# Attention kernel: one PSUM bank for the weighted values, three for the ring of scores

### What does this kernel compute?

```python
def reference(x, cond_256, ...):
    x = _L0_cond_ref(x, cond_256, ...)   # scaled RMS norm, gated GELU FFN, quantised down projection
    x = _L1_cond_ref(x, cond_256, ...)   # bottleneck adapter with generated weights
    x = _L2_cond_ref(x, cond_256, ...)   # layer norm plus tanh bias
    x = _L3_cond_ref(x, cond_256, ...)   # attention and SwiGLU, as below
    return x
...
        def _attention(x, W_q, W_k, W_v, W_o):
            b, l, dm = x.shape
            d_head = dm // N_HEADS
            scale = sqrt(N_HEADS / dm)
...
            attn = jax.nn.softmax(scale * jnp.einsum('bnqd,bnkd->bnqk', q, k), axis=-1)
            o = jnp.einsum('bnqk,bnkd->bnqd', attn, v)
            o = o.transpose(0, 2, 1, 3).reshape(b, l, dm)
            return o @ W_o.T
...
        x = x + a_alpha * _attention(_ada_rmsnorm(x, t, attn_gamma_w, attn_beta_w), W_q, W_k, W_v, W_o)
        f_alpha = (t @ ffn_alpha_w.T)[:, None, :]
        return x + f_alpha * _swiglu(_ada_rmsnorm(x, t, ffn_gamma_w, ffn_beta_w), gate_w, hidden_w, out_w, out_b)
```

### Which lines change?

The weighted values get one bank, used by every head and by the sum of squares in turn, with one semaphore. The score ring gets the bank that this sets free: three banks instead of two in steps 1 to 7 and in all boundaries, four instead of three in the part ahead of step 0 and in step 0. The transposed ring keeps its banks. Order of work and operations are unchanged; waits that must cover all banks name one key more.

```diff
@@ -1146,14 +1146,16 @@
 def ring_uses():
 
 
     head = [("s" if i == "prep" or g < 2 else "t", (i, g)) for i, gs in HEAD for g in gs]
-    parts = [(None, head, 3)]
+    parts = [(None, head, {"s": 4, "t": 3})]
     for b in range(NB):
-        parts += [(b, step_order(b), 3 if b == 0 else 2), (b, boundary_order(b), 2)]
-    table, latest, count = {}, {"s": -1, "t": -1}, {(r, k): 0 for r in "st" for k in range(3)}
+        few = {"s": 3, "t": 2}
+        parts += [(b, step_order(b), {"s": 4, "t": 3} if b == 0 else few), (b, boundary_order(b), few)]
+    table, latest, count = {}, {"s": -1, "t": -1}, {(r, k): 0 for r in "st" for k in range(4)}
     for b, order, banks in parts:
         for ring, key in order:
-            k = latest[ring] = (latest[ring] + 1) % banks
+            k = latest[ring] = (latest[ring] + 1) % banks[ring]
             table[0 if b is None and key[0] == "prep" else b, key] = ring, k, count[ring, k]
             count[ring, k] += 1
     return table, count
@@ -1216,15 +1218,15 @@
         p_hi, p_lo = split_p[:, 0:2], split_p[:, 2:4]
         halves = split_p
 
-        ps_s = ctx.enter_context(nc.psum_tensor("ps_s", [P, 2, S], F32))
+        ps_s = ctx.enter_context(nc.psum_tensor("ps_s", [P, 3, S], F32))
         ps_t = ctx.enter_context(nc.psum_tensor("ps_t", [P, 2, S], F32))
         ps_f = ctx.enter_context(nc.psum_tensor("ps_f", [P, 2, S], F32))
-        ps_av = ctx.enter_context(nc.psum_tensor("ps_av", [P, 2, S], F32))
-
-        filled = {ring: [sem(f"{ring}_filled{i}") for i in range(3)] for ring in "st"}
-        emptied = {ring: [sem(f"{ring}_emptied{i}") for i in range(3)] for ring in "st"}
+        ps_av = ctx.enter_context(nc.psum_tensor("ps_av", [P, S], F32))
+        filled = {ring: [sem(f"{ring}_filled{i}") for i in range(4)] for ring in "st"}
+        emptied = {ring: [sem(f"{ring}_emptied{i}") for i in range(4)] for ring in "st"}
         f_filled, f_emptied = pair_of("f_filled"), pair_of("f_emptied")
-        av_emptied = pair_of("av_emptied")
+        av_emptied = sem("av_emptied")
         w_in = [sem(f"w_in{i}") for i in range(WRING)]
         presets = sem("presets")
         pattern_step = sem("pattern_step")
@@ -1267,7 +1269,7 @@
         g_lo_done = sem("g_lo_done")
         out_stored = sem("out_stored")
 
-        banks = {"s": [ps_s[:, 0, :], ps_s[:, 1, :], ps_f[:, 0, :]], "t": [ps_t[:, 0, :], ps_t[:, 1, :], ps_f[:, 1, :]]}
+        banks = {"s": [ps_s[:, 0, :], ps_s[:, 1, :], ps_s[:, 2, :], ps_f[:, 0, :]], "t": [ps_t[:, 0, :], ps_t[:, 1, :], ps_f[:, 1, :]]}
 
         def wait_filled(eng, b, key):
             ring, k, before = RING_USES[b, key]
@@ -1303,7 +1305,7 @@
 
         def av_uses(b, h):
 
-            return (9 - h % 2) * b + h // 2
+            return (NH + 1) * b + h
 
         def f_use(n, e):
             return e % 2, (EVENTS // 2) * n + e // 2
@@ -1469,7 +1471,7 @@
                 def add_chunks(n, k):
                     if k == 0:
                         src = xa
-                        wait_all_emptied(pool, n - 1, [("prep", i) for i in (2, 3, 4)])
+                        wait_all_emptied(pool, n - 1, [("prep", i) for i in (1, 2, 3, 4)])
                     else:
                         src = sq
                         pool.wait_ge(sq_done, 2 * (n - 1) + k)
@@ -1636,12 +1638,11 @@
 
                 def weigh(b, h):
 
-                    bank, before = h % 2, av_uses(b, h)
                     pe.wait_ge(p_lo_done, (2 * NH) * b + 2 * h + 2)
-                    if not (isinstance(b, int) and b == 0 and h < 2):
-                        pe.wait_ge(av_emptied[bank], before)
+                    if av_uses(b, h) > 0:
+                        pe.wait_ge(av_emptied, av_uses(b, h))
                     for qb in range(4):
-                        out = ps_av[:, bank, qb * VW:(qb + 1) * VW]
+                        out = ps_av[:, qb * VW:(qb + 1) * VW]
                         cols = slice(qb * P, (qb + 1) * P)
                         for kb in range(4):
                             nc.tensor.matmul(out, p_hi[:, h % 2, kb, cols], v_one[:, kb, h, :],
@@ -1662,15 +1663,15 @@
 
                 def sum_squares(n):
                     pe.wait_ge(sumsq_ready, n + 1)
-                    pe.wait_ge(av_emptied[0], 9 * n + 8)
-                    nc.tensor.matmul(ps_av[:, 0, :], t["ones"][:], sumsq[:], start=True, stop=True)\
+                    pe.wait_ge(av_emptied, av_uses(n, NH))
+                    nc.tensor.matmul(ps_av[:], t["ones"][:], sumsq[:], start=True, stop=True)\
                         .then_inc(sumsq_done, 1)
 
                 def step(b, last):
                     feed = b > 0
                     if b == 1:
-                        for ring in "st":
-                            pe.wait_ge(emptied[ring][2], RING_TOTAL[ring, 2])
+                        for ring, k in (("s", 3), ("t", 2)):
+                            pe.wait_ge(emptied[ring][k], RING_TOTAL[ring, k])
                     if feed:
                         ffn(b, b - 1, 0, FFN_FIRST)
                     pe.wait_ge(stack_in, (16 * 24) * b + 16 * 24)
@@ -1800,8 +1801,7 @@
                     nc.scalar.activation(p_hi[:, h % 2, two, :], prob[:, two, :], ACT.Copy).then_inc(p_hi_done, 1)
 
                 def o_high(b, gp, last):
-                    for h in (HG * gp + 2, HG * gp + 3):
-                        act.wait_ge(av_emptied[h % 2], av_uses(b, h) + 1)
+                    act.wait_ge(av_emptied, av_uses(b, HG * gp + 3) + 1)
                     if gp >= 1:
                         wait_filled(act, b, ("turn_hi", gp - 1))
                     elif not (isinstance(b, int) and b == 0):
@@ -2011,7 +2011,7 @@
                         .then_inc(is_emptied(b, ("s", n)), 1)
 
                 def negative_max(b, gp, last):
-                    wait_all_emptied(dve, b, [("s", 16 * gp + i) for i in (13, 14, 15)])
+                    wait_all_emptied(dve, b, [("s", 16 * gp + i) for i in (12, 13, 14, 15)])
                     if gp >= 1:
                         wait_filled(dve, b, ("row", gp - 1))
                     elif not (isinstance(b, int) and b == 0):
@@ -2026,20 +2026,20 @@
 
                 def normalise(b, h):
 
-                    bank, gp, r = h % 2, h // HG, h % HG
-                    ps = ps_av[:, bank, 0:4 * VW].rearrange("p (q c) -> p q c", q=4)
+                    gp, r = h // HG, h % HG
+                    ps = ps_av[:, 0:4 * VW].rearrange("p (q c) -> p q c", q=4)
                     first = (2 * NH) * b + 2 * h
                     dve.wait_ge(av_done, NH * b + h + 1)
-                    nc.vector.reciprocal(rz[:, bank, :], ps[:, :, 2 * DH]).then_inc(rz_part, 1)
-                    both = ps_av[:, bank, 4 * VW:4 * VW + P].rearrange("p (q d) -> p q d", q=4)
+                    nc.vector.reciprocal(rz[:, h % 2, :], ps[:, :, 2 * DH]).then_inc(rz_part, 1)
+                    both = ps_av[:, 4 * VW:4 * VW + P].rearrange("p (q d) -> p q d", q=4)
                     nc.vector.tensor_reduce(both, ps[:, :, 0:2 * DH].rearrange("p q (u d) -> p q d u", u=2),
                                             AX.X, ALU.add).then_inc(rz_part, 1)
                     dve.wait_ge(rz_part, first + 2)
                     if r == 0 and not (isinstance(b, int) and b == 0 and gp < 2):
                         dve.wait_ge(on_done, GROUPS * b + gp - 1)
                     nc.vector.tensor_tensor(o_nat[:, gp % 2, :, r * DH:(r + 1) * DH], both,
-                                            rz[:, bank, :].unsqueeze(2).broadcast_to((P, 4, DH)), ALU.mult)\
-                        .then_inc(av_emptied[bank], 1)
+                                            rz[:, h % 2, :].unsqueeze(2).broadcast_to((P, 4, DH)), ALU.mult)\
+                        .then_inc(av_emptied, 1)
 
                 def o_low(b, gp, last):
                     dve.wait_ge(on_hi_done, GROUPS * b + gp + 1)
```

More of the change, by code:

```diff
@@ L1845, in f_root @@
                     act.wait_ge(sumsq_done, b + 1)
-                    nc.scalar.activation(rstd[:], ps_av[:, 0, :], ACT.Sqrt, bias=t["eps6"][:], scale=1.0 / D)\
-                        .then_inc(av_emptied[0], 1)
+                    nc.scalar.activation(rstd[:], ps_av[:], ACT.Sqrt, bias=t["eps6"][:], scale=1.0 / D)\
+                        .then_inc(av_emptied, 1)
                 def f_high(n, c):
@@ L1958, in centre @@
                     ps = wait_filled(dve, b, key)
-                    wait_all_emptied(dve, b, [("prep", c) for c in (2, 3, 4)])
+                    wait_all_emptied(dve, b, [("prep", c) for c in (1, 2, 3, 4)])
                     nc.vector.scalar_tensor_tensor(out=xa[:], in0=ps.unsqueeze(1).broadcast_to((P, C, S)),
@@ L2078, in f_inverse @@
                     if half == 0:
-                        dve.wait_ge(av_emptied[0], 9 * b + 9)
+                        dve.wait_ge(av_emptied, av_uses(b + 1, 0))
                     cols = slice(half * S // 2, (half + 1) * S // 2)
```

### Where does the old version spend its time?

How to read it: one execution, slowest core, us unless ns; L and a number is a source line. 1 busy time by engine, 2 the same in 40 slices (tenths; PEclk the granted TensorE clock), 3 DMA queues, 4 the chain that set the end, 5 groups by cost and what they waited for, 6 DMA issues and landing times. The chain is left out here.

```text
span 2889.8 us, 44073 instructions
## 1 busy us (share of the span) xinstructions
PE 2728.4 (94%) x17908; PEld 1340.2 (46%) x17938; DVE 1760.7 (61%) x2448; ACT 1338.4 (46%) x1813; POOL 828.3 (29%) x453
## 2 busy tenths in 40 slices
PE   8999999999998878999989989999999999999999
PEld 4444454444444334445445444444444544544544
DVE  5778778778776574663664565466467366466332
ACT  4333333333332384365366267357446536636521
POOL 0400000000001162354165056046236415605511
PEclk9999999999998878999999999999999999999999
DMA  5544444344774503324422621622432352261232
GB/s 205 182 150 165 145 145 159 124 168 161 227 247 119 153 1 95 110 68 123 137 69 88 168 74 67 175 73 80 132 118 74 109 147 68 72 168 66 67 117 88
DMA packets 181578, 354.23 MB, mean 123 GB/s; under 512 B 46592, under 2 KB 104064, under 8 KB 175104
## 3 DMA queue, kind: packets, MB, share of 16 engines
q1 hardware_dynamic: 181376, 351.41, 38.2%
HBM read 280.05 MB, written 54.53 MB: 116 GB/s over the span
## 5 line engine op out<-in xcount | busy, mean ns | idle before, releaser
L1610 PE MATMUL ps_f<-f_hi,ring 128*128 128x512 f16 x2048 | 661.9, 380 | 9.1 <-DVE f_lo L2094 9.1
L1503 POOL TENSOR_TENSOR split_p<-prob,split_p 128x1024 f16<-128x1024 f32 x256 | 544.6, 2130 | 362.1 <-ACT split_p L1800 361.8
L2010 DVE TENSOR_REDUCE q_max<-ps_s 128x1 f32<-128x512 f32 x490 | 333.6, 685 | 132.9 <-PE ps_s L1618 132.0
L543 PE MATMUL ps_u<-h_hi,up_hi 128*128 128x512 f16 x1024 | 390.3, 381 | 11.1 <-DVE h_lo L768 11.0
L1791 ACT ACTIVATE prob<-ps_t 128x512 f32<-128x512 f32 x491 | 287.8, 592 | 230.1 <-PE ps_t L1634 203.4
L544 PE MATMUL ps_u<-h_lo,up_hi 128*128 128x512 f16 x1024 | 390.5, 381 | 0.0
L545 PE MATMUL ps_u<-h_hi,up_lo 128*128 128x512 f16 x1024 | 390.1, 381 | 0.0
L1610 PE MATMUL ps_f<-f_lo,ring 128*128 128x512 f16 x1024 | 388.7, 380 | 0.0
L1488 POOL TENSOR_TENSOR g_lo<-g,g_hi 128x512 f16<-128x512 f32 x128 | 165.4, 1292 | 705.3 <-ACT g_hi L1828 705.3
L1610 PEld LDWEIGHTS ps_f<-f_hi,ring 128*128 128x128 f16 x2048 | 199.3, 98 | 253.9 <-DVE f_lo L2094 13.5
L1610 PE MATMUL ps_f<-g_hi,ring 128*128 128x512 f16 x1024 | 314.3, 379 | 0.0
(11 more groups left out here) (282 smaller groups left out, 4443.3 us busy)
## 6 DMA issues: line engine op xcount, KB each, us to landing
ring<-in_hyper SPq DMA_DIRECT2D x128, 512.0 KB, 4.2
ring<-split_gh SPq DMA_DIRECT2D x128, 512.0 KB, 3.3
ring<-split_attn SPq DMA_DIRECT2D x64, 512.0 KB, 4.2
ring<-split_out SPq DMA_DIRECT2D x64, 512.0 KB, 3.8
qs<-split_p SPq DMA_DIRECT2D x96, 128.0 KB, 4.5
ks<-split_p SPq DMA_DIRECT2D x96, 128.0 KB, 4.6
x_next<-in_x SPq DMA_DIRECT2D x8, 1024.0 KB, 6.9
ring<-in_up SPq DMA_DIRECT2D x16, 512.0 KB, 4.6
```

Of the source, the lines that this page charges most:

```text
L543: nc.tensor.matmul(bank, hi, h0_hi[:, c, :], start=(c == 0), stop=False)
L1503: nc.gpsimd.tensor_tensor(p_lo[:, h % 2, two, :], prob[:, two, :], p_hi[:, h % 2, two, :], ALU.subtract).then_inc(p_lo_done, 1)
L1610: mm = nc.tensor.matmul(ps_f[:, bank, :], lo if term == 2 else hi, r_lo if term == 1 else r_hi, start=(q == 0), stop=(q == count - 1))
L2010: nc.vector.tensor_reduce(q_max[:, gp % 2, qb, r:r + 1], ps, AX.X, ALU.max)\
```

### How long did it take before?

| what | value |
|---|---|
| profiled execution, its own time | 2891.64 us |
| its span | 2889.8 us |
| PE busy | 2728.4 us (94%) |
| DVE, ACT, POOL busy | 1760.7, 1338.4, 828.3 us |
| 1660 to 1880 us (in fed steps), busy | PE 209.63, DVE 120.61, ACT 123.36, POOL 97.30 us; granted clock 1.00 |
| 991 to 1122 us (step 0), busy | PE 94.91, DVE 79.43, ACT 88.88, POOL 74.75 us; granted clock 0.70 |
| DVE normalises a head, three operations, median of each | 173, 402 and 291 ns |

### Did it help?

Change in run time: +0.46%.

The kernel after takes 2901.95 us (median of 6 runs, 2901.21 to 2903.23); the kernel before, run beside it, 2889.14 us. The ratio is 1.0046 with a 95% interval of 1.0034 to 1.0058. The profiled execution of the kernel after took 2903.23 us, with a span of 2901.4 us, 11.6 us over the 2889.8 us of before.

What follows compares the result with a forecast made beforehand. TensorE was taken to bound steps 1 to 7 at full clock. The terms 24.4 + 2 + 3 + 2 - 5 gave about 26 us off 2888, so 2862 us, 8 times in 10 between 2851 and 2878.

Steps and rivals of the forecast that it cites:

- a removed TensorE wait comes off the end nearly in full: Steps 1 to 7: TensorE busy some 210 of 220 us, VectorE and ScalarE near 120, so only TensorE idle time counts.
- 24.4 us of waits: Score waits for the bank used two turns earlier, six steps each: 10.4, 5.2, 3.9 and 4.9 us; nearly all to go.
- The sum had 5 us for this: Given back from the gain for longer waits for the negative maxima, where VectorE has a backlog: 5 us.
- the wait for the last preparation result would only move to the next score: Turn behind the last preparation result: its 14.5 us mostly stay, as the next score needs that bank; 2 us off.
- a fourth bank takes 3 us off step 0: Step 0, fourth score bank replacing a third: 3 of the 7.8 us of q_max waits go; GpSimd probabilities hold TensorE too.
- one bank for weighted values costs nothing: Weighing waits for the previous head's normalising, but heads are four slots apart (over 7 us), so it is free.
- The way to the other side: Normalising queued on VectorE holds 128 weighings by 0.2 us, score waits move on: about 15 us net added; slower: 0.03.

### Why was the prediction wrong?

A gain of 26 us was forecast, to 2862 us, and the kernel lost 12.8 us.

**Main cause.** The third score bank removed the waits that it was expected to remove, but they came back at later instructions, most of them in one piece, and TensorE's clock fell to half at the end of that piece. The piece lies ahead of the row of negative maxima of the second group of heads, four small matmuls that turn what VectorE has computed. In steps 1 to 6 (one item of the batch each) the idle time of TensorE is 61.5 us before and 61.1 us after, but the wait at this row grew from 1.25 to 3.92 us in each step, and the granted clock is at half (1.2 instead of 2.4 GHz) for 54.6 us instead of 10.2. Most of these steps went from 235.6 to 238.9 us. With 16 overwritten matmuls put into that one wait, and the rest left as it was, the kernel took 2884.7 us, 17 us less: so the clock made the kernel slower. That is still only 3.3 us below the kernel before, which took 2888.0 us beside it: so the rest of the forecast gain was lost in the waits that came back. With the row computed two slots later and no added matmuls the kernel took 2863.5 us. The Trainium skill has the pattern in "TensorE: Matmul & The Clock Gate", section "HAM oscillation — how this bites in real kernels": a wait repeated in a loop, there one for a DMA, sends the engine back to half rate in every turn. The trace agrees: the granted clock is at half at this row in all six steps, for 6.8 us in five of them (granted clock 0.80 over the 17 us around it).

**That a removed TensorE wait comes off the end nearly in full** is the step that failed. It took 24.4 us of waits, of scores for a bank that still held a preparation result or a turned block, as free-standing. They were not. At slot 32 of the 90 slots of a step the row of negative maxima needs a result of VectorE, which first has to work off the preparation result of slot 30 (an addition of 2.29 us, four scalings of 1.92 us together, a row maximum, two negations). TensorE reached the row earlier and waited there. The sum had 5 us for this; measured, the waits for the negative maxima in steps 1 to 7 rose from 14.4 to 39.1 us, 24.7 us more. A further 5.0 us of waits for ScalarE's `prob` at the transposed scores are new.

**That VectorE's chain would keep its length** was assumed without being said. It started 2.2 us earlier in the step and ended 0.3 us earlier, because its scalings and the first negation now lay beside GpSimd operations and took 1.86 us longer. VectorE's busy time rose by 31.2 us in all with the same instructions, 26.7 us of it in the negations. Of the 64 negations, 10 began while GpSimd was splitting probabilities in the kernel before and 25 in the kernel after, and each of these 35 lasted until 0.03 to 0.04 us past the end of that GpSimd operation. "GPSIMD Engine Reference" in the Trainium skill, section "Specifications", says that GpSimd shares its SBUF interfaces with VectorE, with contention for VectorE instructions that have two SBUF inputs or run in a mode using two ports. The traces agree: in a kernel with the single bank for weighted values but the old two score banks, the second negation took 2.11 us where it began 0.05 us behind a 2.13 us GpSimd operation, and in the kernel before, at the same place, 0.18 us where it began 0.01 us ahead of it. That this lengthening is needed for the loss was not tried by itself.

**That the clock would stay full** was taken from the granted clock of 1.00 in the fed steps before, and the sum had no term for it. The measured loss goes with it: in steps 1 to 6 idle time fell by 0.4 us, half clock grew by 44.4 us, and the time by 12.5 us.

**That the wait for the last preparation result would only move to the next score** was right: 14.5 us at the turn of a block of attention output became 13.9 us at the score in the fed steps. The 2 us taken off for it were 0.6.

**That a fourth bank takes 3 us off step 0** did not come: the waits there for the row maxima fell from 7.8 to 7.2 us over the whole execution, and step 0 with its boundary took 144.5 us before and 144.8 us after.

**That one bank for weighted values costs nothing** was right about waits: in the kernel after, no weighing in steps 1 to 7 waits for the normalising by VectorE. The kernel with this half of the change alone nevertheless took 2896.8 us, 8.8 us over the one before, with 6.8 us of half clock in every other step (239.2 and then 235.8 us) and small shifts against GpSimd. Why the half clock comes in these steps is open. What part of the full change's 12.8 us this would be was not separated.

**The way to the other side**, with 2903 us, named nearly the measured time, but by luck: its mechanism, each of 128 weighings held by 0.2 us behind the normalising, is not in the trace. Only its half about waits that move on was true in part, and they moved mostly to the row and not to the next score.

The forecast gain exists: with the row moved by two slots the kernel takes 2863.5 us, and moving the row without the rest of the change takes 2894.0 us. The change was sound in its aim and needed the next wait behind it to be moved as well.

### What carries over to other kernels?

When a wait of an in-order engine is removed, look for the next instruction on it whose data come from the same slow producer, and work out when that producer is done, not only how long the old wait was; if the consumer can be put later, do both edits together. Compare where idle time lies as well as how much there is: on TensorE, with the same sum of idle time, a wait of 3.9 us in each of six steps cost 12.5 us more than waits of 2.4 us at most. Read the granted clock of the stretch in both traces before explaining a difference of a few tenths of a per cent, and note short VectorE operations that last as long as the GpSimd operation beside them.

### What did the runs show of the hardware that was not expected?

- Work that is thrown away can pay: 96 matmuls in a wait took the kernel from 2901.95 to 2884.68 us, by keeping the granted clock at its upper level.
- Waits of 1.7 and 2.4 us are at times followed by 3.4 us of half clock, and at times not, in the same kernel: with the single bank for weighted values alone, steps that do the same take 239.2 and 235.8 us. What decides it stays open. The wait of 3.92 us was followed by it in all six steps. In the kernel with the filled wait a step with 3.4 us of half clock took 236.35 us and one without 234.95 us.
- A 128x16 operation of VectorE takes 0.17 us alone and 2.11 us when a GpSimd operation of 2.13 us has begun 0.05 us ahead of it. A difference of 0.06 us in the start decides between the two. It is not slowed in part: all 35 such operations that began during a GpSimd split, in the kernels before and after, ended with it, within 0.04 us.
